# Moving the other batch's feed-forward norm copies, the attention norm and the softmax denominators between the last units of a head pair

## The chip, the cores and the metric

The kernel runs on the 8 NeuronCores of one Trainium2 chip. Each core computes two of the sixteen batches on its own; nothing is exchanged. The metric is the device time of the slowest core, in microseconds. Five engines of a core work here: TensorE (PE in the profile; PEld its weight loads), VectorE (DVE), ScalarE (ACT), GpSimd (POOL) and SyncE (SP, which only starts transfers). Each runs its own list of instructions in order and waits on semaphores that the others raise.

## The reference

```python
# x: 16 x 512 x 128; 16 heads of 64; 8 experts, top 2
x = x + 0.5 * ffn(layernorm(x))    # ffn 1: route, 8 experts, two are kept
x = x + attn(layernorm(x))         # rotary Q and K, causal softmax, values, output product
x = x + 0.5 * ffn(layernorm(x))    # ffn 2, same weights as ffn 1
return x
```

## The kernel before

All of a core's work stands in lists written by hand, one for each engine, with a prologue, a body and an epilogue. The body goes over the core's two batches (b is 0 and 1) and, in each, over eight **pairs** of heads (p is 0 to 7): sixteen steps of 10 to 14 us. The names "pair 1 of batch 0" and "step 1" mean the same here, and pair 0 of batch 1 is step 8.

In a step the scores of a pair are made in three **units**: unit 0 has the last tile of queries (512 keys wide), unit 1 the tiles of 384 and 128, unit 2 the tile of 256; each for two heads. The way of a unit is: scores on PE (L564), maxima on DVE (L1185, it also moves the scores to `probs` in SBUF), exponentials on ACT (L820), transposes on PE (L578), copies to `probsT` on ACT (L832), and the product with the values on PE (L601, once a pair, a step later). Scores go to five PSUM banks in turn, so that scores(p, 2) can only start when the copies of unit 0 of head 0 of the same pair are done, and scores(p, 1) when those of unit 2 of head 0 of the pair before are done.

`invert` on DVE takes the reciprocal of a pair's denominators (L1195, `inv_den`) and spreads it to 128x512 (L1198, `inv_wide`); it waits for the exponentials of the pair's unit 2. PE turns `inv_wide` (L614) in the step after, ACT copies it to `R` (L842), and DVE's `normalise` multiplies (L1210).

Beside this each step has products for pairs to come: Q and K of the pair after next (PE L535 to L539), rotated by DVE (L1142, L1143) and POOL (L1356 multiplies, L1362 adds). And it has further work in named slots (`mid`, `post`, `end`, `late`, in the table `EXTRAS`): `V` values (PE L413 to L416, copied by ACT L810), `Y1` and `Y2` experts of the first and second feed-forward part of the *other* batch (multiplied with the gates by DVE L1099 into `Z`, then summed by POOL L1376 to L1386), `O` the output product (PE L634, added by DVE L1242), and the norms. A norm is turned on PE (`T`, `T1`, `T2`: L434). For `T1` and `T2` DVE copies the turned bank to `xT_full` (L1011), ACT rounds that to `xT_hi` (L759), and DVE subtracts (`xT_lo`, L1018). For `T`, the attention norm, ACT (L761) and DVE read the bank itself. `L1` and `L2` are the routers' products (PE L444), copied by ACT (L765).

The units Q, K, V, Y, O, R (the turned denominators), T and L share two PSUM banks in turn, in the order of the table: each can only start when the unit two places before it has been read. `T1` counts as read when `xT_lo` is made. DVE's own table `VECTOR` places the norms' sums (`S`), their application (`A`, L998 and L1004, writing `xn`), the ranking of experts (`G`) and the gates (`P`).

## Time and profile before

| what | us |
|---|---|
| median of 3 runs (249.19, 250.47, 250.92) | 250.47 |
| the profiled execution, device time | 250.9 |
| its span on the slowest core (first to last instruction) | 249.1 |
| spans of the eight cores | 246.5 to 249.1 |
| PE busy in the span | 236.8 |
| DVE, ACT, POOL busy | 183.9, 158.4, 120.6 |

All times inside the execution are counted from the start of the slowest core's span (core 6). The profiled execution took 1.8 us more than that span. A matmul's end is modelled, so that a busy PE can still be held up a little; what can be read well is when a group starts and how long PE was idle ahead of it.

### The profile page before, as it was taken

The numbers are of one execution on the slowest core, as the hardware profiler recorded it, in microseconds if no ns is written. First come the engines' busy times: TensorE is split into PE (matmuls) and PEld (weight loads), VectorE is DVE, ScalarE is ACT, GpSimd is POOL, SyncE is SP. The second block draws the span as 40 slices with busy tenths as digits, with TensorE's granted clock in tenths as the row PEclk, the third lists the DMA queues.
The fourth block names the chain that finished last, engine by engine and source line by source line (L and its number), as shares of the span: only waits on it lengthen the run. The fifth ranks groups of instructions, "written<-read, shape, count | busy, mean of one in ns | idle before, by whom it ended". The sixth has DMA issues, their size and how long they took to land.

```text
span 249.1 us, 4477 instructions; the slowest of 8 cores (246.5 to 249.1 us)
## 1 busy us (share of the span) xinstructions
PE 236.8 (95%) x1432; PEld 157.1 (63%) x1432; DVE 183.9 (74%) x622; ACT 158.4 (64%) x488; POOL 120.6 (48%) x116
## 2 busy tenths in 40 slices
PE   7999999789999999989999999899999999999995
PEld 5777665456655758455766575555667665666865
DVE  2777899868966885988565649796674996645694
ACT  2257348486667366667678766878668478585473
POOL 1124747790949567855261705443816070224434
PEclk9999999997999999999999999999999999999999
DMA  5990000000000000000000000000000000000011
GB/s 115 328 319 27 0 0 1 3 0 1 0 3 1 0 3 1 1 0 3 0 3 0 0 4 0 1 0 3 0 1 3 0 0 3 1 0 4 0 32 53
DMA packets 4342, 5.69 MB, mean 23 GB/s; under 512 B 608, under 2 KB 2912, under 8 KB 4192
## 3 DMA queue, kind: packets, MB, share of 16 engines
q1 hardware_dynamic: 3616, 5.18, 6.7%
q10 hardware_dynamic: 704, 0.24, 0.4%
q8 instruction: 11, 0.18, 0.3%
q14 instruction: 11, 0.09, 0.1%
HBM read 4.89 MB, written 0.52 MB: 22 GB/s over the span
## 4 chain that ended last, share of the span: by engine, by line
PE 66%; DVE 12%; ACT 9%; POOL 5%; DMA 3%; issue 3%; SPq 1%; DVEq 0%; POOLq 0%
PE banks L564 14%; PE banks L578 12%; PE banks L601 11%; PE banks L634 6%; ACT probs L820 4%; PE banks L413 4%; DVE probs L1185 3%; PE banks L416 3%; DMA probsT<-in_L_ffn_Wo_dram 3%; PE banks L414 3%; PE banks L535 3%; PE banks L614 2%; PE banks L539 2%; PE banks L536 2%; DVE rot L1143 2%
## 5 line engine op out<-in xcount | busy, mean ns | idle before, releaser
L820 ACT ACTIVATE probs<-probs,negmax 128x512 f32<-128x512 f32 (+3 forms) x128 | 70.5, 555 | 21.9 <-DVE negmax L1185 21.9
L1185 DVE CUSTOM_DVE_ANT_0 probs<-banks,causal 128x512 f32<-128x512 f32 (+3 forms) x128 | 56.0, 486 | 30.9 <-PE banks L564 30.9
L832 ACT ACTIVATE probsT<-banks 128x512 f32<-128x512 f32 (+3 forms) x128 | 48.6, 435 | 31.5 <-PE banks L578 31.2
L1356 POOL TENSOR_TENSOR rot<-rot,tables 128x512 f32<-128x512 f32 x30 | 38.4, 1280 | 59.1 <-DVE rot L1143 57.9
L578 PEld LDWEIGHTS banks<-ident,probs 128*128 128x128 f32 x320 | 35.4, 142 | 30.1 <-issue 15.1
L564 PE MATMUL banks<-rot 64*128 64x512 f32 (+3 forms) x256 | 47.5, 470 | 3.5 <-ACT probsT L832 3.1
L578 PE MATMUL banks<-ident,probs 128*128 128x128 f32 x320 | 47.1, 282 | 0.1
L1362 POOL TENSOR_TENSOR rot<-rot 128x512 f32<-128x512 f32 x30 | 39.0, 1301 | 2.4
L601 PE MATMUL banks<-probsT,V 128*64 128x128 f32 (+3 forms) x256 | 38.2, 439 | 0.0
L564 PEld LDWEIGHTS banks<-rot 64*128 64x128 f32 x256 | 21.0, 187 | 20.5 <-ACT probsT L832 11.0
L820 ACT ACTIVATION_READ_ACCUMULATOR probs<-probs,negmax 128x1 f32 x128 | 24.6, 192 | 0.0
L601 PEld LDWEIGHTS banks<-probsT,V 128*64 128x64 f32 x256 | 15.8, 136 | 13.2 <-issue 10.6
L1376 POOL TENSOR_TENSOR Z<-Z 128x512 f32<-128x512 f32 x8 | 10.2, 1276 | 27.0 <-DVE Z L1099 26.9
L1143 DVE STREAM_SHUFFLE rot<-banks 128x512 f32<-128x512 f32 x30 | 22.1, 737 | 0.0
L1142 DVE TENSOR_TENSOR rot<-banks,tables 128x512 f32<-128x512 f32 x30 | 20.6, 686 | 0.0
L421 PE MATMUL banks<-zeros 128*128 128x512 f32 x48 | 14.9, 438 | 1.3 <-POOL zeros L1426 1.3
L535 PE MATMUL banks<-xT_hi,W_hi 128*128 128x512 f32 x32 | 15.3, 478 | 0.6 <-issue 0.4
L634 PEld LDWEIGHTS banks<-WoT,OT 128*128 128x128 f32 x128 | 15.1, 192 | 1.0 <-issue 0.8
L634 PE MATMUL banks<-WoT,OT 128*128 128x128 f32 x128 | 15.7, 276 | 0.0
L413 PE MATMUL banks<-M_hi,xT_hi 128*128 128x512 f32 x30 | 13.2, 441 | 0.5 <-ACT V L810 0.4
L539 PE MATMUL banks<-xT_lo,W_hi 128*128 128x512 f32 x32 | 12.8, 399 | 0.3 <-DVE xT_lo L1018 0.3
L810 ACT ACTIVATE V<-banks 128x512 f32<-128x512 f32 x16 | 9.5, 602 | 4.9 <-PE banks L416 4.9
(108 smaller groups left out, 342.4 us busy)
## 6 DMA issues: line engine op xcount, KB each, us to landing
wn<-in_L_attn_W_qkv_dram SPq DMA_DIRECT2D x1, 1024.0 KB, 9.9
probsT<-in_L_ffn_Wi_dram SPq DMA_DIRECT2D x2, 256.0 KB, 5.2
probsT<-in_L_ffn_Wo_dram SPq DMA_DIRECT2D x2, 256.0 KB, 7.7
wn<-in_L_attn_W_qkv_dram SPq DMA_DIRECT2D x1, 512.0 KB, 11.0
WoT<-in_L_attn_W_o_dram SPq DMA_DIRECT2D x1, 512.0 KB, 11.2
tables<-in_cos_q_dram SPq DMA_DIRECT2D x1, 256.0 KB, 8.1
tables<-in_sin_q_dram SPq DMA_DIRECT2D x1, 256.0 KB, 7.9
tables<-in_cos_k_dram SPq DMA_DIRECT2D x1, 256.0 KB, 8.1
```

What stands on the lines that cost most here:

```text
L413: pe.matmul(o, l_hi, r_hi, start=True, stop=False)
L535: pe.matmul(o, W_hi[:, w, cols], xT_hi[""][:, :], start=True, stop=False)
L564: mm = pe.matmul(unit_bank(pair, u, a)[:, at:at + n], rot[OWN[a], r, 0, q], rot[OWN[a], r, 2, 0:n], start=(i == UNITS[u][0]), stop=(i == U ...
L578: mm = pe.transpose(unit_bank(pair, u, a)[:, to:to + P], probs[:, a, at:at + P], ident[:, :])
L601: mm = pe.matmul(banks[a * DK:(a + 1) * DK, O_BANK, j * P:S], V[:, j, hd * DK:(hd + 1) * DK], probsT[:, a, j, j * P:S], start=(j == QT - 1 ...
L634: mm = pe.matmul(o[:, i * P:(i + 1) * P], OT[:, p, i * P:(i + 1) * P], WoT[:, p, :], start=(p == pairs[0] and (i == 0 or last and i == QT ...
L820: ex = act.activation(probs[:, a, cols], probs[:, a, cols], ACT.Exp, scale=-1.0, bias=negmax[:, a, i:i + 1], accum_out=den[:, p % 2, i, a: ...
L832: cp = act.activation(probsT[:, a, 0:i + 1, i * P:(i + 1) * P], of.rearrange("p (j c) -> p j c", c=P), ACT.Copy)
L1143: dve.stream_shuffle(rot[:, r, n + 1, :], o, mask=swap).then_inc(shared_read_dve, 1)
L1185: mx = dve.tensor_tensor_reduce(probs[:, a, cols], unit_bank(pair, u, a)[:, at:at + (i + 1) * P], causal[:, S - (i + 1) * P:S], -1.0, 3e38 ...
L1356: pool.tensor_tensor(rot[:, r, n + 1, :], rot[:, r, n + 1, :], tables[:, n + 1, :], ALU.mult).then_inc(sin_done, 1)
L1362: pool.tensor_tensor(rot[:, r, n, :], rot[:, r, n, :], rot[:, r, n + 1, :], ALU.add).then_inc(qk_sum, 1)
```

## The change: what it does

Nothing is added or taken away; the same instructions stand in another order, and some semaphores are counted in another way.

1. **T1 and T2.** `low` is split into `full` (the copy to `xT_full`) and `low` (the subtraction). The bank of a `T1` or `T2` is free once `full` is done. In batch 0 the `T1` of batch 1, turned at the end of pair 0, is no longer copied there: DVE copies it in pair 1 behind the maxima of unit 0, ACT rounds it behind the exponentials of unit 0, and DVE subtracts behind the maxima of unit 1.
2. **invert.** In pairs 0 and 1 of batch 0 and in the very last pair it keeps its place among the slots (that of pair 0 now stands in pair 1, behind `full`). In all others it stands behind the units of `late`.
3. **The attention norm of batch 1** in pair 5 of batch 0: DVE's sums stand ahead of the rotation of K, the application ahead of the maxima of unit 2. POOL first takes the root, waits until all of `xn` is there, and then does both halves of K's rotation.
4. **ACT's `end` slot** stands ahead of the exponentials of unit 2, from pair 2 of batch 0 on. The slots hold V7 in pair 2 of batch 0, and in batch 1 V4 in pair 0, V6 in pair 1 and L2 in pair 4.

```diff
@@ -169,7 +170,7 @@
-READER = {"V": "act", "R": "act", "L1": "act", "L2": "act"}
+READER = {"T1": "full", "T2": "full", "V": "act", "R": "act", "L1": "act", "L2": "act"}
@@ -405,7 +407,7 @@
         free = shared.free(*unit)
         if free:
-            pe.wait_ge(shared_read_act if free[0] == "act" else shared_read_dve, free[1])
+            pe.wait_ge({"act": shared_read_act, "dve": shared_read_dve, "full": full_done}[free[0]], free[1])
         return banks[:, shared.bank(unit[0], unit[1] + unit[2], unit[3] if len(unit) > 3 else 0), :]
     def split_product(o, l_hi, l_lo, r_hi, r_lo, low_parts=lambda: None):
@@ -422,7 +424,12 @@
     def both_parts(w, b, sh):
-        pe.wait_ge(shared_read_dve, shared.read["dve"]("T" + w, b, sh))
+        if w:
+            pe.wait_ge(low_done, routes("L" + w, b, sh))
+        else:
+            pe.wait_ge(shared_read_dve, shared.read["dve"]("T", b, sh))
     def turn(w, b, sh, warm=0):
@@ -892,6 +899,8 @@
                 copy_pt(b, sh, pp, 2)
             route_exps(b, p, "mid", first, last)
             exps(b, p, 0)
+            if first and p == 1:
+                high("1", b, 1)
             if started:
                 run(extras(p, "mid", first, last), b, first)
                 exps(b, p, 1)
@@ -908,10 +917,14 @@
             copy_pt(b, 0, p, 1, (0,))
             if not started:
                 run(extras(p, "post", first, last), b, first)
-            exps(b, p, 2)
+            if first and p < 2:
+                exps(b, p, 2)
             run(extras(p, "end", first, last), b, first)
+            if not (first and p < 2):
+                exps(b, p, 2)
             copy_pt(b, 0, p, 1, (1,))
-            run(extras(p, "late", first, last), b, first)
+            if started:
+                run(extras(p, "late", first, last), b, first)
     def epilogue():
         copy_pt(B - 1, 0, NPAIR - 1, 2)
@@ -1004,19 +1017,21 @@
             dve.tensor_scalar(xn[:, i, :], X[:, (b + sh) * QT + i, :], meanvar[:, i, 0:1],
                               rstd[:, i:i + 1], ALU.subtract, ALU.mult).then_inc(xn_done, 1)
-    def low(w, b, sh, between=lambda: None):
-
-        o = bank_of("T" + w, b, sh)
+    def full(w, b, sh):
+        dve.tensor_copy(xT_full[:, :], bank_of("T" + w, b, sh)).then_inc(full_done, 1)
+    def low(w, b, sh):
         if w:
-            dve.tensor_copy(xT_full[:, :], o).then_inc(full_done, 1)
-            between()
             dve.wait_ge(full_done, routes("L" + w, b, sh))
-            o = xT_full[:, :]
+            o, done = xT_full[:, :], low_done
+        else:
+            o, done = bank_of("T", b, sh), shared_read_dve
         dve.wait_ge(high_done, norms("T" + w, b, sh))
-        dve.tensor_tensor(xT_lo[w][:, :], o, xT_hi[w][:, :].bitcast(F32), ALU.subtract
-                          ).then_inc(shared_read_dve, 1)
+        dve.tensor_tensor(xT_lo[w][:, :], o, xT_hi[w][:, :].bitcast(F32), ALU.subtract).then_inc(done, 1)
     def rank_experts(w, b, sh):
@@ -1244,6 +1259,8 @@
     def run(units, b):
         for kind, sh, i in units:
             if kind[0] == "T":
+                if kind[1:]:
+                    full(kind[1:], b, sh)
                 low(kind[1:], b, sh)
             elif kind[0] == "Y":
                 weigh_experts(kind[1:], b, sh, i)
@@ -1297,22 +1315,31 @@
             nsh, pn = after(p, 2)
             started, more = not (first and p == 0), not (last and nsh)
+            opens_norm = p == NORM_PAIR and not last
             maxima(b, p, 0)
+            if first and p == 1:
+                full("1", b, 1)
+                invert(b, 0, 0)
             own(b, p, "a", first, last)
             if started and more:
                 rotate(b, nsh, pn, 0)
             run(extras(p, "mid", first, last), b)
             maxima(b, p, 1)
+            if first and p == 1:
+                low("1", b, 1)
             if not started:
                 rotate(0, 0, 1, 0)
             elif more:
+                if opens_norm:
+                    own(b, p, "b", first, last)
                 rotate(b, nsh, pn, 2)
-            own(b, p, "b", first, last)
+            if not opens_norm:
+                own(b, p, "b", first, last)
             own(b, p, "c", first, last)
             own(b, p, "d", first, last)
+            own(b, p, "n", first, last)
             maxima(b, p, 2)
             run(extras(p, "post", first, last), b)
-            own(b, p, "n", first, last)
             if started:
                 normalise(b, sh, pp, first)
             run(extras(p, "end", first, last), b)
@@ -1320,9 +1347,14 @@
             if not started:
                 rotate(b, nsh, pn, 0)
                 rotate(b, nsh, pn, 2)
-            invert(b, 0, p)
+            closing = last and p == NPAIR - 1
+            if started and (closing or first and p < 2):
+                invert(b, 0, p)
             own(b, p, "f", first, last)
-            run(extras(p, "late", first, last), b)
+            if started:
+                run(extras(p, "late", first, last), b)
+            if not (closing or first and p < 2):
+                invert(b, 0, p)
     def epilogue():
         finish_attention(B - 1, NPAIR - 1)
@@ -1455,7 +1487,12 @@
             elif more:
                 sum_rotated(b, nsh, pn, 0)
             run(extras(p, "mid", first, last), b)
-            if started and more:
+            if p == NORM_PAIR and not last:
+                roots(b, p, "b", first, last)
+                pool.wait_ge(xn_done, norms("T", b, 1) * QT)
+                sum_rotated(b, nsh, pn, 2)
+            elif started and more:
                 sum_rotated(b, nsh, pn, 2, lambda: roots(b, p, "b", first, last))
             for n in LOWER_WEIGHTS.get(p, ()) if first else ():
                 lower_weights(n)
```

DVE at the end of pair 0 of batch 0 and the start of pair 1 (L1143 is the rotation of pair 2's K; L1185 with 512 are the maxima of unit 0 of pair 1). Before:

```order
L1143 STREAM_SHUFFLE rot<-banks 128x512
L1195 RECIPROCAL inv_den<-den 128x8
L1198 COPY inv_wide<-inv_den 128x512
L1011 COPY xT_full<-banks 128x512
L1018 TENSOR_TENSOR xT_lo<-xT_full,xT_hi 128x512
L1185 ISA probs,negmax<-banks,causal 128x512
```

And now, where the same instructions have the lines L1158, L1210, L1213, L1022, L1034 and L1200:

```order
L1158 STREAM_SHUFFLE rot<-banks 128x512
L1200 ISA probs,negmax<-banks,causal 128x512
...
L1022 COPY xT_full<-banks 128x512
L1210 RECIPROCAL inv_den<-den 128x8
L1213 COPY inv_wide<-inv_den 128x512
L1157 TENSOR_TENSOR rot<-banks,tables 128x512
...
L1034 TENSOR_TENSOR xT_lo<-xT_full,xT_hi 128x512
L1157 TENSOR_TENSOR rot<-banks,tables 128x512
```

The maxima of unit 0 now stand ahead of all four; `invert` and `full` stand between them and the rotation of Q, and the subtraction between the maxima of unit 1 and the rotation of K.

ACT at the end of pair 2 of batch 0 (V6 and its `probsT` copy, then V7 and the exponentials of unit 2). Before:

```order
L810 ACTIVATE V<-banks 128x512
L832 ACTIVATE probsT<-banks 128x3x128
L832 ACTIVATE probsT<-banks 128x128
L820 ACTIVATE probs,den<-probs,negmax 128x256 x2
L810 ACTIVATE V<-banks 128x512
```

Now:

```order
L817 ACTIVATE V<-banks 128x512
L839 ACTIVATE probsT<-banks 128x3x128
L839 ACTIVATE probsT<-banks 128x128
L817 ACTIVATE V<-banks 128x512
L827 ACTIVATE probs,den<-probs,negmax 128x256 x2
```

The second value copy has gone ahead of the two exponentials.

DVE in pair 5 of batch 0, from behind the maxima of unit 1 to the first maxima of pair 6. Before:

```order
L1142 TENSOR_TENSOR rot<-banks,tables 128x512
L1143 STREAM_SHUFFLE rot<-banks 128x512
L958 MEMSET carrier 128x1
L976 BN_STATS stats<-X 128x6 x4
L983 MEMSET carrier 128x1
L985 BN_AGGR meanvar<-stats 128x2 x4
L989 TENSOR_SCALAR var_eps<-meanvar 128x4
L1185 ISA probs,negmax<-banks,causal 128x256
...
L1004 TENSOR_SCALAR xn<-X,meanvar,rstd 128x128 x4
L1210 TENSOR_TENSOR OT<-banks,R 128x512
L1195 RECIPROCAL inv_den<-den 128x8
L1198 COPY inv_wide<-inv_den 128x512
L1018 TENSOR_TENSOR xT_lo<-banks,xT_hi 128x512
```

Now:

```order
L989 BN_STATS stats<-X 128x6 x4
L996 MEMSET carrier 128x1
L998 BN_AGGR meanvar<-stats 128x2 x4
L1002 TENSOR_SCALAR var_eps<-meanvar 128x4
L1157 TENSOR_TENSOR rot<-banks,tables 128x512
L1158 STREAM_SHUFFLE rot<-banks 128x512
L1017 TENSOR_SCALAR xn<-X,meanvar,rstd 128x128 x4
L1200 ISA probs,negmax<-banks,causal 128x256
...
L1225 TENSOR_TENSOR OT<-banks,R 128x512
L1034 TENSOR_TENSOR xT_lo<-banks,xT_hi 128x512
L1210 RECIPROCAL inv_den<-den 128x8
L1213 COPY inv_wide<-inv_den 128x512
```

The sums passed the rotation, the application passed the maxima, and `invert` went behind the subtraction.

## Rows read from the trace of the kernel before

**Rows 1.** The page's first part: busy time and share of the span

```profile
PE 236.8 (95%) x1432; PEld 157.1 (63%) x1432; DVE 183.9 (74%) x622; ACT 158.4 (64%) x488; POOL 120.6 (48%) x116
```

**Rows 2.** The view of the cores: span and mean granted clock

```profile
core 0: 247.5 us, clock 1.000
core 1: 249.1 us, clock 0.993
...
core 6: 249.1 us, clock 0.993
```

**Rows 3.** Busy time by stretch on core 6; the column behind POOL is PE's granted clock

```profile
55.00:60.00 5.00, 5.00 (x19) 3.08 (x19) 3.21 (x11) 2.97 (x10) 1.52 (x2) 0.66 0.00 0
```

**Rows 4.** Timeline, pairs 0 to 1 of batch 0: start, us, engine, line [idle before <-releaser]

```profile
43.84 0.43 DVE L1198 COPY inv_wide<-inv_den 128x512 f32<-128x512 f32 x1
45.48 1.26 POOL L1356 TENSOR_TENSOR rot<-rot,tables 128x512 f32<-128x512 f32 x1
45.63 1.66 DVE L1018 TENSOR_TENSOR xT_lo<-xT_full,xT_hi 128x512 fp32r<-128x512 f32 x1 [0.77 <-ACT xT_hi L759]
45.85 1.14 PE L564 MATMUL banks<-rot 64*128 64x384 f32 x8 [1.08 <-ACT probsT L832]
47.21 0.68 DVE L1185 CUSTOM_DVE_ANT_0 probs<-banks,causal 128x512 f32<-128x512 f32 x1
47.39 0.47 PE L535 MATMUL banks<-xT_hi,W_hi 128*128 128x512 f32 x1 [0.41 <-issue]
49.67 0.54 DVE L1185 CUSTOM_DVE_ANT_0 probs<-banks,causal 128x384 f32<-128x384 f32 x1
51.49 0.60 PE L614 MATMUL banks<-ident,inv_wide 128*128 128x128 f32 x4
53.07 0.70 PE L564 MATMUL banks<-rot 64*128 64x256 f32 x4 [0.98 <-ACT probsT L832]
```

**Rows 5.** Timeline, end of pair 3: a spread of the inverse under a POOL instruction

```profile
83.61 1.26 POOL L1376 TENSOR_TENSOR Z<-Z 128x512 f32<-128x512 f32 x1 [2.29 <-DVE Z L1099]
83.92 1.25 DVE L1198 COPY inv_wide<-inv_den 128x512 f32<-128x512 f32 x1
```

**Rows 6.** Timeline, end of pair 2 of batch 0

```profile
70.96 0.51 PE L413 MATMUL banks<-M_hi,xT_hi 128*128 128x512 f32 x1 [0.42 <-ACT V L810]
71.86 1.13 PE L564 MATMUL banks<-rot 64*128 64x512 f32 x4
71.97 0.69 DVE L1099 TENSOR_TENSOR Z<-banks,gate 128x512 f32<-128x512 f32 x1 [0.25 <-PE banks L416]
72.74 1.28 POOL L1376 TENSOR_TENSOR Z<-Z 128x512 f32<-128x512 f32 x1 [3.49 <-DVE Z L1099]
```

**Rows 7.** Timeline, attention norm between pairs 5 and 6, and unit 2 of pair 6

```profile
109.85 1.01 PE L434 MATMUL banks<-ident,xn 128*128 128x128 f32 x4 [0.85 <-DVE xn L1004]
110.90 0.60 ACT L761 ACTIVATE xT_hi<-banks 128x512 fp32r<-128x512 f32 x1
111.60 0.69 DVE L1018 TENSOR_TENSOR xT_lo<-banks,xT_hi 128x512 fp32r<-128x512 f32 x1
112.20 0.68 DVE L1185 CUSTOM_DVE_ANT_0 probs<-banks,causal 128x512 f32<-128x512 f32 x1
118.86 0.70 PE L564 MATMUL banks<-rot 64*128 64x256 f32 x4
```

**Rows 8.** Timeline, T2 between pairs 1 and 2 of batch 1, and unit 2 of pair 2

```profile
159.78 0.66 PE L434 MATMUL banks<-ident,xn 128*128 128x128 f32 x4 [0.38 <-ACT V L810]
160.36 1.13 PE L564 MATMUL banks<-rot 64*128 64x512 f32 x4
161.20 0.63 ACT L759 ACTIVATE xT_hi<-xT_full 128x512 fp32r<-128x512 f32 x1 [0.44 <-DVE xT_full L1011]
162.54 0.68 DVE L1185 CUSTOM_DVE_ANT_0 probs<-banks,causal 128x512 f32<-128x512 f32 x1
168.44 0.70 PE L564 MATMUL banks<-rot 64*128 64x256 f32 x4
```

More of the change, by code:

```diff
@@ L109 @@
 FIRST_LOWER_WEIGHTS = (1, 2, 3)
+NORM_PAIR = 5
 LOWER_WEIGHTS = {1: (4,), 2: (5,)}
@@ L184, in __init__ @@
         self.ready = Counts(units)
-        self.read = {who: Counts([u for u in units if reader_of(u) == who]) for who in ("act", "dve")}
+        self.read = {who: Counts([u for u in units if reader_of(u) == who]) for who in ("act", "dve", "full")}
     def bank(self, *unit):
@@ L320, in build @@
                 asem(n) for n in ("shared_ready", "shared_read_act", "shared_read_dve"))
-            stats_done, agg_done, eps_done, rstd_done, xn_done, high_done, full_done = (
-                asem(n) for n in ("stats_done", "agg_done", "eps_done", "rstd_done", "xn_done", "high_done", "full_done"))
+            stats_done, agg_done, eps_done, rstd_done, xn_done, high_done, full_done, low_done = (
+                asem(n) for n in ("stats_done", "agg_done", "eps_done", "rstd_done", "xn_done", "high_done", "full_done",
+                                  "low_done"))
             g_top, g_cmp, g_mul, g_add, g_rank, g_take, g_tot, g_inv, g_pick, g_scaled, g_over = (
@@ L1270, in prologue @@
                         norm_apply("1", 0, 0)
+                        full("1", 0, 0)
                         low("1", 0, 0)
```

## The prediction, made before the changed kernel ran

> **What bounds the kernel.** I read the busy times first: PE is busy 236.8 of 249.1 us, the others much less [rows 1]. So only what keeps PE from starting can be won, about 12 us in all, much of it at the two ends. The view of the cores comes next: six cores take 246.5 to 247.5 us at full clock, cores 1 and 6 take 249.1 at a mean of 0.993 [rows 2]. On core 6 the loss is in one place: from 55 to 60 us the granted clock is 0.66 on average, so for about 3.4 us PE had 1.2 instead of 2.4 GHz [rows 3]. It costs 249.1 - 247.5 = 1.6 us against the slowest of the undisturbed cores, and these two cores set the time. Third the timeline, at the places the diff touches, for idle times of PE in brackets: 1.08, 0.41 and 0.98 us at pairs 0 to 1 [rows 4], 0.42 at the end of pair 2 [rows 6], 0.85 ahead of the attention norm [rows 7], 0.38 ahead of T2 [rows 8].
>
> One measure is needed for the rest. In a step DVE begins the maxima of unit 0, and the way from there (rotation of Q, maxima of unit 1, ACT's exponentials, its first copy) opens scores of unit 2. In pair 2 of batch 1 the maxima begin at 162.54 and scores of unit 2 at 168.44: 5.9 us, the shortest that full steps show, so I take it for the length of this way. PE, which began this step's scores at 160.36, had 8.1 us of own work up to there and came just then [rows 8]. In pair 6 of batch 0 it is 118.86 - 112.20 = 6.7: PE's own work is the longer way there, by 0.8 us [rows 7]. So a later start of a step's maxima costs nothing until some 0.8 to 1.1 us are used up.
>
> **Pairs 0 to 1 (T1).** Before, DVE is free of K's rotation at 43.7 (the reciprocal, 0.2 us, stands between it and 43.84), then does `inv_wide`, `xT_full`, waits 0.77 for ACT and makes `xT_lo`; the maxima of unit 0 begin at 47.21, those of unit 1 at 49.67, and scores of unit 2 at 53.07 after 0.98 us of idle PE [rows 4]. Meanwhile scores of unit 1 lacked 1.08 us because ACT's copy stood behind `xT_hi`, and K's product 0.41 because the bank counted as read only with `xT_lo` [rows 4]. Now the maxima begin at 43.7; two of them take 1.2 (49.67 - 47.21 less a rotation of 1.24), `xT_full` 0.6: 45.5. The reciprocal takes 0.2, so `inv_wide` comes up at 45.7. POOL is then in its product for K, which ran from 45.48 to 46.74 [rows 4]; it may begin 0.1 earlier, since nothing takes its port. The trace shows what that does: under a POOL instruction that began 0.3 before it, `inv_wide` took 1.25 us and not 0.43, ending 0.3 after POOL's [rows 5], and `xT_lo` took 1.66 and not 0.69 [rows 4, 7]. So `inv_wide` ends at about 46.9, the rotation of Q at 48.1, and the maxima of unit 1 begin at 48.1 instead of 49.67. From there the way is the same 3.4 us (53.07 - 49.67): scores of unit 2 at 51.5 instead of 53.07, **1.6 us earlier**. PE itself no longer waits at scores of unit 1 nor at K: the idle time saved up to `inv_wide`'s turn at 51.49 is 1.08 + 0.41 = 1.5, with small matters 1.7, so it ends that turn at 50.4 and idles 1.1 us. `xT_lo` itself, now between the maxima of unit 1 and the rotation of K, is 0.7 to 1.7 us long and hidden: DVE has from 49.5 to the scores' end at 52.1 for it and 1.2 of rotation. Bounds: 2.4 if `inv_wide` is not held up (then all comes 0.8 earlier, and PE's arrival is the limit), 1.2 if POOL holds DVE twice. I take 1.6, since the row is of the same instruction.
>
> The Trainium skill says of this port (SBUF: State Buffer, Who interferes with whom) that a copy between SBUF operands can take a second port pair that GpSimd also needs, and that the later one of the two is blocked until the other is done. The rows agree, 1.25 for 0.43 us; by a rule of plain sharing the copy would be short and the sum would be that of the first rival.
>
> **The clock.** The loss on cores 1 and 6 came after 0.98 us of idle PE, followed by the scores of unit 2 (64 rows of the array), four transposes and the router's products of 8 columns [rows 3, 4]. In my reckoning the same list follows an idle time of 1.1 us. So I expect the loss to stay, on one core or another. The Trainium skill adds (TensorE: Matmul & The Clock Gate, The HAM clock gate) that the gate is set by how busy the array has been, at moments not tied to a kernel's start; two cores of eight in this trace agree.
>
> **Pair 2 (V7).** The second expert product waited for V7's copy, 0.42 us [rows 6]. The copy now runs as soon as V7 is there, ahead of the exponentials of unit 2. These are turned only behind the next step's scores of unit 0, 1.1 us of PE [rows 6], which covers their delay. PE gains 0.4. Against it: `invert` is now behind both products into `Z`. The second one starts POOL's sum (72.74 behind 71.97 + 0.69 [rows 6]), and `inv_wide` comes right after it and is held for POOL's 1.28. The maxima of pair 3 then begin at 71.97 - 0.4 + 0.7 for the product, 0.2 for the reciprocal and 1.3 for the held copy, 73.8, and + 5.9 = 79.7, where PE arrives at 71.86 - 0.4 + 8.1 = 79.5. Of 0.4 some 0.2 may be lost; I take **0.4**, bounds 0.1 and 0.6. The value copies of batch 1 find no waiting PE except at T2, and the router copy moves 0.2 us ahead on ACT, hidden behind PE.
>
> **The attention norm.** PE waits 0.85 for `xn` and then turns it slowly (1.01 against 0.66 at T2 [rows 7, 8]). With sums and root a rotation (1.24 us) earlier and POOL waiting, `xn` is ready before PE: scores of pair 6 begin 1.2 earlier. But ACT reaches `xT_hi` at 110.90 behind exponentials that nothing moves, `xT_lo` follows at 111.60, PE's third product of Q needs it, and `invert` now comes after it: 0.65 us more before the maxima, 112.9 instead of 112.20 [rows 7]. 112.9 + 5.9 = 118.8, against 118.86 now. So the 1.2 are given back within the step: **0.05**, bounds 0 and 0.6. POOL's rotation of pair 7's K ends over 1 us later, but is read a step later.
>
> **T2.** The turn waits 0.38 for V6's copy [rows 8], which now goes ahead of the exponentials. But `xT_hi` then comes behind them, behind the copies and V7, bound by ACT's own queue and at best 0.2 before 161.20; `xT_lo` ends 1.3 after it, 162.3, and `invert` (done before in DVE's free time ahead of the turn) now stands behind it, 0.65 us: maxima at 162.9 instead of 162.54. PE had no room there [rows 8], so scores of unit 2 come **0.3 later**; bounds 0.4 earlier, 0.7 later.
>
> **The other deferred inverses.** In nine more steps `invert` goes behind an `O` or `Y` unit or stays where it was. It waited for the exponentials while such units could be done, so DVE ends at the same time or 0.25 later, within the 0.8. In pair 6 of batch 1, where no products of Q and K cover, DVE stood at the inverse for exponentials while a `Z` product was ready; I count 0.15 won, as an estimate between 0 and the 0.6 of the spread itself.
>
> **Sum.** -1.6 - 0.4 - 0.05 + 0.3 - 0.15 = -1.9 us on the span of 249.1: 247.2. The execution takes 1.8 more, 249.0 for the profiled one at 250.9. The median of the runs is 0.4 lower, so I predict **248.6 us**, 0.75% below 250.47. For this case, with the bounds, 247.6 to 250.0.
>
> **Rivals.** *First: the clock loss goes too.* Idle times of 1.08 and 0.41 vanish, and if `inv_wide` falls into a gap between POOL's instructions, the third shrinks to 0.3. For it: the stretch as a whole is denser, and 0.98 us of idle was enough on two cores only. Against: the POOL row of 45.48. Then the slowest core is an undisturbed one, 1.6 lower: 248.6 - 1.6 = 247.0 us; with the shorter idle time 246.4. *Second: the gains are given back.* After pair 1 the work on DVE and ACT is no shorter, and each step's maxima have only about 1 us of room. If the deferred inverses and their POOL waits use it up in three or four steps, 0.4 each, 1.9 shrinks to 0.4: 250.1. *Third, slower.* The mechanism is the same, from the point at which `invert` ends over 1.1 us after a step's scores of unit 0. It costs 0.65, or 1.5 with POOL's lock, in each step where it stands last on DVE. If there is no room at all in five of the eleven steps with units ahead of it, at 0.9 each, that is +4.5 - 1.9 = 2.6 us: 253.1. What speaks against it is the idle DVE ahead of maxima and the 0.8 us of pair 6 [rows 7]. That the change does not do what it says can be left out, since the order of the instructions shows each move.
>
> **How the numbers follow.** The forecast has 0.53, the first rival 0.30, the second 0.12, the third 0.05. The range for 8 in 10 reaches from 246.4, the lower figure of the first rival, to 250.3, just past the second. A measurement of this kernel can tell about 1% from no change, which is 247.97 and 252.97 us. Faster by over 1%: nearly all of the first rival and an eighth of the forecast, 0.36; slower by over 1%: 0.04; within 1%: 0.60.
>
> **What would show it.** Right: maxima of unit 0 of pair 1 near 43.7 and of unit 1 near 48.1; `inv_wide` of pair 0 at 1.2 us; PE idle 1 us ahead of scores of unit 2 of pair 1 and nowhere else there; one or two cores at 0.993; V7 and T2 without their waits; the attention norm's turn without a wait, but scores of unit 2 of pair 6 no more than 0.1 earlier relative to pair 5. Wrong: `inv_wide` at 0.43 in pair 0, all cores at 1.000, or PE idle ahead of unit 2 in pairs 3, 6 or 10.

## The result, and the profile of the changed kernel

| | before | changed |
|---|---|---|
| median, us (four executions each, beside one another) | 250.69 | 247.29 |
| ratio, 95% interval | | 0.9867 [0.9838, 0.9896] |
| the same, ten more of before and four of the changed kernel | 250.85 | 247.22, 0.9857 [0.9837, 0.9877] |
| profiled execution, its slowest core's span | 250.9, 249.1 | 247.42, 245.6 |

The change takes 3.4 us, 1.3%, with an interval wholly beyond 1%. 248.6 was predicted: the time lies in the range for 8 in 10, but the likeliest case went down to 247.6 only, and of the chances 0.60 stood on "within 1%" and 0.36 on what came. Six executions of the experiments, two each of before, e3 and e9, had the cores of one die at a mean clock of 0.82 to 0.97 and took 21 to 31 us longer; no figure here includes them. Below, a core is **hit** when its mean clock is 0.993, and undisturbed otherwise. The page of the changed kernel [rows 1] and its view of the cores [rows 2]:

```profile
PE 236.1 (96%) x1432; PEld 157.4 (64%) x1432; DVE 182.9 (74%) x622; ACT 158.6 (65%) x488; POOL 120.7 (49%) x116
```

```profile
core 0: 244.8 us, clock 1.000
core 1: 245.0 us, clock 1.000
core 2: 245.6 us, clock 0.993
core 3: 245.4 us, clock 0.998
```

Busy times are nearly as before (PE 0.7 us less). The gain is idle time of PE, and one thing more: core 2 is hit, but ends only 0.2 us behind an undisturbed one, where a hit core had ended 1.6 behind the next. Its clock was at the lower level from 53 to 56 us, the same place in the program as [rows 3]:

```profile
50.00:53.00 3.00, 2.46 (x18) 2.07 (x19) 1.84 (x6) 2.58 (x9) 2.65 (x3) 0.96 0.00 0
53.00:56.00 3.00, 3.00 (x12) 1.95 (x10) 2.35 (x7) 1.84 (x7) 1.51 (x2) 0.50 0.00 0
56.00:59.00 3.00, 3.00 (x15) 1.70 (x17) 2.75 (x8) 2.03 (x7) 0.00 (x0) 0.97 0.01 3
```

The timeline of core 2 at the places of [rows 4], as start, duration, engine, line, and in brackets the idle time ahead and what ended it. This core began its first scores at 31.96 us and core 6 of before at 32.90, so add 0.94 to compare.

```profile
42.68 0.67 DVE L1200 CUSTOM_DVE_ANT_0 probs<-banks,causal 128x512 f32<-128x512 f32 x1
43.76 1.14 PE L571 MATMUL banks<-rot 64*128 64x384 f32 x8
44.41 1.29 POOL L1388 TENSOR_TENSOR rot<-rot,tables 128x512 f32<-128x512 f32 x1
44.72 1.26 DVE L1213 COPY inv_wide<-inv_den 128x512 f32<-128x512 f32 x1
47.14 0.53 DVE L1200 CUSTOM_DVE_ANT_0 probs<-banks,causal 128x384 f32<-128x384 f32 x1
48.95 0.60 PE L621 MATMUL banks<-ident,inv_wide 128*128 128x128 f32 x4
50.54 0.70 PE L571 MATMUL banks<-rot 64*128 64x256 f32 x4 [0.99 <-ACT probsT L839]
```

Scores of unit 1 no longer wait. The copy to `inv_wide` is held by POOL, 1.26 us, and scores of unit 2 wait 0.99. End of pair 2 [rows 6]:

```profile
66.89 0.60 ACT L817 ACTIVATE V<-banks 128x512 f32<-128x512 f32 x1
67.83 0.39 PE L415 MATMUL banks<-M_hi,xT_hi 128*128 128x512 f32 x1
69.48 1.28 POOL L1408 TENSOR_TENSOR Z<-Z 128x512 f32<-128x512 f32 x1 [2.77 <-DVE Z L1114]
69.55 1.50 DVE L1213 COPY inv_wide<-inv_den 128x512 f32<-128x512 f32 x1
70.97 0.68 DVE L1200 CUSTOM_DVE_ANT_0 probs<-banks,causal 128x512 f32<-128x512 f32 x1
```

The product of the expert starts without a wait, and the deferred copy is held for 1.50 us right ahead of the maxima. The attention norm [rows 7]:

```profile
104.17 0.70 PE L571 MATMUL banks<-rot 64*128 64x256 f32 x4
105.73 0.60 PE L441 MATMUL banks<-ident,xn 128*128 128x128 f32 x4
107.55 0.61 ACT L768 ACTIVATE xT_hi<-banks 128x512 fp32r<-128x512 f32 x1
108.31 0.47 PE L542 MATMUL banks<-xT_hi,W_hi 128*128 128x512 f32 x1 [0.29 <-ACT xT_hi L768]
109.10 0.43 DVE L1213 COPY inv_wide<-inv_den 128x512 f32<-128x512 f32 x1
109.44 0.68 DVE L1200 CUSTOM_DVE_ANT_0 probs<-banks,causal 128x512 f32<-128x512 f32 x1
115.31 0.70 PE L571 MATMUL banks<-rot 64*128 64x256 f32 x4
```

The turn is quick and not waited for. From the maxima to scores of unit 2 it is 5.87 us, the 5.9 of the prediction. T2 [rows 8]:

```profile
155.68 0.60 PE L441 MATMUL banks<-ident,xn 128*128 128x128 f32 x4
158.81 0.43 DVE L1213 COPY inv_wide<-inv_den 128x512 f32<-128x512 f32 x1
159.16 0.68 DVE L1200 CUSTOM_DVE_ANT_0 probs<-banks,causal 128x512 f32<-128x512 f32 x1
165.02 0.70 PE L571 MATMUL banks<-rot 64*128 64x256 f32 x4 [0.68 <-ACT probsT L839]
```

The turn's wait is gone, and one of 0.68 stands ahead of unit 2, where there was none.

**A ledger.** On undisturbed cores the times from one unit's scores to the next's agree within 0.04 us from core to core, but for five single gaps, so that two kernels can be subtracted gap by gap. This table has, from one undisturbed core of each kernel, how much longer or shorter than before the gap was that ends at the scores named. All gaps between first scores and pair 7 of batch 1 that differ by more than 0.06 stand here. "p2 u2" is unit 2 of pair 2; the kernels alone are the first four experiments, and an empty cell is a gap that did not change.

| gap ends at | changed | T1 alone | inverse alone | norm alone | values alone |
|---|---|---|---|---|---|
| batch 0, p1 u1 | -1.16 | -1.14 | | | |
| p1 u2 | -0.42 | -0.44 | | | |
| p2 u2 | +0.18 | +0.22 | | | |
| p3 u0 (V7) | -0.70 | | | | -0.70 |
| p3 u2 | +0.15 | | +0.16 | | |
| p6 u0 (norm) | -1.39 | | +0.17 | -1.39 | |
| p6 u1 | +0.78 | | | +0.78 | |
| p6 u2 | +0.15 | | | | |
| batch 1, p2 u0 (T2) | -0.60 | | | | -0.60 |
| p2 u2 | +0.73 | | +0.55 | | +0.53 |
| p6 u2 | -0.26 | | -0.26 | | -0.26 |
| sum | -2.5 | -1.4 | +0.6 | -0.6 | -1.0 |

### The profile page after: what moved, and what is told of

Same layout as the page of the kernel before. It is cut to its first block, busy times and chain, and to the rows that moved or that the text cites. A ratio compares the mean times of both kernels' runs of the same rounds, so it can differ in the third digit from the quotient of the medians.

```text
span 245.6 us, 4477 instructions; the slowest of 8 cores (244.5 to 245.6 us)
## 1 busy us (share of the span) xinstructions
PE 236.1 (96%) x1432; PEld 157.4 (64%) x1432; DVE 182.9 (74%) x622; ACT 158.6 (65%) x488; POOL 120.7 (49%) x116
## 4 chain that ended last, share of the span: by engine, by line
PE 66%; DVE 14%; ACT 12%; issue 4%; POOL 3%; DVEq 0%; POOLq 0%
PE banks L571 13%; PE banks L585 12%; PE banks L608 10%; PE banks L641 6%; ACT probs L827 6%; DVE probs L1200 4%; PE banks L415 4%; PE banks L418 3%; PE banks L416 3%; PE banks L423 3%; ACT probsT L839 2%; PE banks L542 2%; PE banks L621 2%; DVE rot L1158 2%; DVE rot L1157 2%
## 5 line engine op out<-in xcount | busy, mean ns | idle before, releaser
L1200 DVE CUSTOM_DVE_ANT_0 probs<-banks,causal 128x512 f32<-128x512 f32 (+3 forms) x128 | 55.9, 483 | 24.6 <-PE banks L571 24.6
L1158 DVE STREAM_SHUFFLE rot<-banks 128x512 f32<-128x512 f32 x30 | 22.0, 735 | 0.0
```

What stands on the lines that cost most here:

```text
L1158: dve.stream_shuffle(rot[:, r, n + 1, :], o, mask=swap).then_inc(shared_read_dve, 1)
L1200: mx = dve.tensor_tensor_reduce(probs[:, a, cols], unit_bank(pair, u, a)[:, at:at + (i + 1) * P], causal[:, S - (i + 1) * P:S], -1.0, 3e38 ...
```

## The experiments

In each comparison the kernel before ran beside, at a median of 250.8. "Undisturbed" and "slowest" are medians over the executions of a kernel: of the spans of undisturbed cores, and of the largest span of an execution.

| kernel | us | ratio, 95% | undisturbed | slowest | cores hit |
|---|---|---|---|---|---|
| before (35 executions) | 250.8 | | 247.2 | 249.0 | 55 of 280 |
| changed (8, both sets) | 247.3 | as above | 244.8 | 245.5 | 11 of 64 |
| e1 T1 alone | 249.24 | 0.9935 [0.9920, 0.9950] | 245.85 | 247.45 | 6 of 32 |
| e2 inverse alone | 251.47 | 1.0011 [0.9994, 1.0028] | 247.7 | 249.65 | 19 of 80 |
| e3 norm alone | 250.15 | 0.9967 [0.9948, 0.9986] | 246.6 | 248.3 | 8 of 56 |
| e4 values alone | 249.75 | 0.9952 [0.9937, 0.9967] | 246.0 | 247.95 | 5 of 32 |
| e5 changed, inverse late in pair 1 | 247.15 | 0.9837 [0.9808, 0.9865] | 244.5 | 245.3 | 0 of 32 |
| e6 changed, start shifted | 249.88 | 0.9953 [0.9927, 0.9979] | 246.45 | 247.55 | 4 of 48 |
| e7 changed, inverse before T2 | 247.88 | 0.9868 [0.9837, 0.9899] | 244.7 | 246.05 | 12 of 32 |
| e8 e5 and e7 together | 246.6 | 0.9823 [0.9795, 0.9852] | 244.2 | 244.75 | 0 of 32 |
| e9 no inverse deferred | 247.03 | 0.9838 [0.9819, 0.9858] | 244.05 | 245.05 | 0 of 32 |
| e10 before, inverse late in pair 1 | 248.77 | 0.9926 [0.9899, 0.9953] | 245.75 | 246.95 | 0 of 32 |

### The four parts alone

Each is the kernel before with one numbered part of the change; the inverse of pair 0, which moves into pair 1, goes with part 1 in e1 and stays in e2. e2 and e4 are, at their core:

```diff
-                            invert(b, 0, p)
+                            closing = last and p == NPAIR - 1
+                            if closing or first and p < 2:
+                                invert(b, 0, p)
                             own(b, p, "f", first, last)
                             run(extras(p, "late", first, last), b)
+                            if not (closing or first and p < 2):
+                                invert(b, 0, p)
```

```diff
-                            exps(b, p, 2)
+                            if first and p < 2:
+                                exps(b, p, 2)
                             run(extras(p, "end", first, last), b, first)
+                            if not (first and p < 2):
+                                exps(b, p, 2)
```

e1 has the lines of the diff with `full`, `low_done` and `high("1", b, 1)`; e3 those with `NORM_PAIR` and `opens_norm`, and `own(b, p, "n", ...)` ahead of the maxima.

> The kernel before with part 1 alone (full and low split, banks of T1 and T2 free after full, T1 of batch 1 and the inverse of pair 0 handled in pair 1). Theory (each part acts where the traces show it): on undisturbed cores scores of unit 2 of pair 1 come 1.6 us earlier, nothing later gives it back, spans 244.9 to 245.9 instead of 246.5 to 247.5. The clock loss stays in number (one or two cores in most executions) but moves, with the earlier stretch, from the cores whose prologue is longest (scores of pair 0 at 32.9 us) to those whose prologue is shortest (31.9), so the time falls by 1.6 + 1.0 = 2.6 us, ratio 0.990. Rival (the loss costs less or is gone because PE is denser from 42 to 50 us): the same time, but the core that loses is again one of long prologue, or none does. Second rival (the loss is independent of all this): ratio 0.9935.

> The kernel before with the inverses alone behind the last units (from pair 2 of batch 0 on). Theory: it pays nothing by itself. At T2 (pair 1 to 2 of batch 1) the maxima come 0.65 us later and so do scores of unit 2, at pair 5 to 6 the 0.65 fits into the 0.8 of room, in pair 6 of batch 1 some 0.2 are won: sum +0.4 us, ratio 1.0 to 1.004. Rival (a ready unit no longer stands behind the wait for exponentials, so DVE gains in every step): 0.5 us or more faster, ratio 0.998 or less.

> The kernel before with the attention norm's move alone (sums ahead of K's rotation, application ahead of the maxima of unit 2, POOL waits for xn). Theory: scores of pair 6 begin 1.2 us earlier, of which about 0.8 is kept at scores of unit 2 since here the inverse is still done before xT_lo: ratio 0.997. Rival of the prediction (all is given back behind xT_hi): 0.05 us, ratio 1.000.

> The kernel before with the end slot ahead of the exponentials alone, from pair 2 of batch 0 on. Theory: 0.42 us at pair 2 of batch 0 and 0.2 at T2, where xT_hi comes 0.2 earlier and the inverse is not in the way: 0.6 us, ratio 0.9975. Rival (PE's wait moves to the delayed exponentials): no change, ratio 1.000, and PE idle ahead of transposes of unit 2.

T1 alone takes 1.4 from the undisturbed cores and 1.6 from the time, the values 1.0 to 1.2, the norm 0.6 to 0.7; the deferred inverse gives no gain, it costs 0.5 to 0.6 on undisturbed cores. e2 and e3 came as expected. e4 gained about twice the 0.6 expected. e1 shortened the undisturbed cores as expected, but not the time: it gave 0.9935, the figure of its second rival (a loss that is independent of the change), where 0.990 was expected. The core hit in its profile was no early one, its first scores began at 33.04 us.

The product of the four ratios is 0.9866, and the whole has 0.9867; so close an agreement is luck, since with the quotient of the medians for e2, 1.0026, the product is 0.988. The ledger is the better sum: the parts have -2.4 and the whole -2.5. The parts meet in T2, where two delays of 0.55 and 0.53 make 0.73 together; at pair 6 of batch 1, where either part removes the same wait of 0.19 us; and at pair 6 of batch 0, where the inverse's 0.17 at unit 0 gives way to 0.15 at unit 2. Two rows at T2, scores of unit 2 in e4 and then in the changed kernel with its inverse put back ahead (e7), show the 0.2 us that the inverse's place is worth against the 0.68 above:

```profile
165.59 0.70 PE L564 MATMUL banks<-rot 64*128 64x256 f32 x4 [0.45 <-ACT probsT L832]
```

```profile
164.38 0.70 PE L571 MATMUL banks<-rot 64*128 64x256 f32 x4 [0.46 <-ACT probsT L839]
```

### The inverse of pair 0 moved behind the maxima of unit 1

```diff
                             if first and p == 1:
                                 full("1", b, 1)
-                                invert(b, 0, 0)
 ...
                             if first and p == 1:
-                                low("1", b, 1)
+                                invert(b, 0, 0)
 ...
                                 normalise(b, sh, pp, first)
+                            if first and p == 1:
+                                low("1", b, 1)
```

> The changed kernel with one more move in pair 1 of batch 0: the inverse of pair 0 stands behind the maxima of unit 1 instead of ahead of Q's rotation, and the subtraction of T1 behind normalise instead of behind the maxima of unit 1. Theory (the copy to inv_wide, held 1.26 us by POOL, is on the way to scores of unit 2): maxima of unit 1 begin 1.4 us earlier, PE's idle 0.99 us ahead of scores of unit 2 falls below 0.2, spans of undisturbed cores 244.0, and since no idle time is left there no core loses its clock: time 245.9 us. Rival A (something else is as late: K's rotation, the turned denominators): 0.3 us or less. Rival B (the clock loss comes from the router's products and short transposes alone, not from the idle time): undisturbed spans fall by 0.8, but in most executions a core still has 0.993.

Timeline of core 0, pairs 1 and 2 (first scores at 32.58):

```profile
46.36 0.53 DVE L1200 CUSTOM_DVE_ANT_0 probs<-banks,causal 128x384 f32<-128x384 f32 x1
47.95 1.35 DVE L1213 COPY inv_wide<-inv_den 128x512 f32<-128x512 f32 x1
50.09 0.70 PE L571 MATMUL banks<-rot 64*128 64x256 f32 x4
52.12 1.77 DVE L1034 TENSOR_TENSOR xT_lo<-xT_full,xT_hi 128x512 fp32r<-128x512 f32 x1
57.33 0.68 DVE L1200 CUSTOM_DVE_ANT_0 probs<-banks,causal 128x512 f32<-128x512 f32 x1
63.19 0.70 PE L571 MATMUL banks<-rot 64*128 64x256 f32 x4 [0.96 <-ACT probsT L839]
```

The inverse is held here too (1.35 us), but behind the maxima, so scores of unit 2 come 1.07 us sooner than in the changed kernel, without a wait. Of this 0.85 is lost again: the low part now delays the maxima of pair 2, and PE waits 0.96 ahead of *its* unit 2. The undisturbed cores gain 0.3 only, where 0.8 was expected, and the time is 247.15 and not 245.9. But no core is hit, which speaks against rival B. The time hardly shows it, because the changed kernel's hit cores cost it so little.

### The inverse ahead of T2, and both

```diff
-                            if started and (closing or first and p < 2):
+                            early = closing or first and p < 2 or last and p == 1
+                            if started and early:
                                 invert(b, 0, p)
 ...
-                            if not (closing or first and p < 2):
+                            if not early:
```

> The changed kernel with the inverse of pair 1 of batch 1 back ahead of T2. Theory: PE's idle time of 0.68 us ahead of scores of unit 2 of pair 2 of batch 1 falls to 0.1 to 0.2, and all behind it comes 0.5 us earlier: ratio to the changed kernel 0.998. Rival (DVE waits for xT_hi there anyway, so the place of the inverse does not matter): no change.

> The two moves of the runs before together (inverse of pair 0 behind the maxima of unit 1 and T1's subtraction behind normalise; inverse of pair 1 of batch 1 ahead of T2). Theory: they add, 0.9 + 0.5 us on undisturbed cores and no clock loss: 245.4 us. Rival: with the first a loss stays: 246.2 us.

The gap at T2 falls from +0.73 to +0.53, as in e4: 0.2 us, where 0.5 was expected, since 0.46 of the wait stays. In the time of e7 nothing of it is seen: 12 of 32 cores were hit, and in three of four executions the slowest core was one of them. With both moves no core is hit, and the time is 246.6, the best of all kernels here, though 1.2 above what the two expected gains would have made. The cores of e7 and of e8:

```profile
core 3: 245.4 us, clock 0.993
core 4: 246.1 us, clock 0.993
core 5: 246.2 us, clock 0.993
core 6: 245.0 us, clock 1.000
```

```profile
core 2: 244.6 us, clock 1.000
core 3: 244.5 us, clock 1.000
core 4: 244.2 us, clock 1.000
```

### The start shifted

```diff
-WARM_SCORES = 1
+WARM_SCORES = 9
```

> The changed kernel with 8 more warming products ahead of the first scores (WARM_SCORES 9 instead of 1); all after them should come about 1.4 us later, and nothing else changes. Theory (which cores lose their clock is a matter of when the idle stretch comes, and the cores hit before the change were those of the longest prologue): the loss is again on cores whose first scores are about 1 us later than on the earliest ones, the slowest core gains the shift and 0.7 to 1.0 us on top: time 249.3 to 249.8 us. Rival (the change has made the loss itself cheaper): the time rises by the shift alone, 248.7 us or less, and the hit core lies within 0.8 us of the others.

Eight more warm-up products ahead of the first scores start everything 1.6 us later, and the undisturbed cores end 1.65 later. Four of 48 cores are hit, at 248.0 to 248.1, again 1.6 above the undisturbed. The time rose by 2.6, the shift and 1.0 more, just above the 249.3 to 249.8 expected and far from the rival's 248.7. But the slowest core rose by 2.05 only: in three of the six executions the time lies 2.3 to 2.8 above the slowest span, and not the usual 1.8; the cause stays open. No core of the profiled execution was hit, so when the hit cores started isn't known. The shift gives no gain, and this rate alone is too small a count to tell what it depends on.

### No inverse deferred, one move on the kernel before, and the changed kernel again

e9 is e5 with every other inverse back in its place, `if started: invert(b, 0, p)` ahead of `own(b, p, "f", ...)`. e10 is the kernel before with one move:

```diff
                             maxima(b, p, 1)
+                            if first and p == 1:
+                                invert(b, 0, 0)
 ...
-                            invert(b, 0, p)
+                            if started:
+                                invert(b, 0, p)
```

> The changed kernel with the inverse of pair zero of batch zero behind the maxima of pair one's second unit and the low part of the other batch's norm behind pair one's normalising, and with no other inverse moved (all from pair two on in their old place, ahead of the late work). By the ledger of steps the deferred inverses cost 0.15 at pair three, 0.15 at the attention norm and 0.21 at the other batch's second norm, and their 0.26 at pair fourteen also comes from the value copy alone: undisturbed cores 243.9 (0.3 below those of the run with both), time 246.3, ratio 0.981 to 0.982, and no core with a clock loss. Rival: the 0.26 at pair fourteen needs the deferred inverse, and the cores end at 244.1 to 244.2, 246.6.

> The kernel before with one move: the inverse of pair zero of batch zero behind the maxima of pair one's second unit. PE's first wait of 1.1 us in pair one (for the low part of the turned norm) stays or shrinks by the inverse's 0.4 us; the second (0.98 us, for the exps of that unit) may go, as the DVE has the maxima earlier. If the clock loss hangs on the second wait alone, no core shows it and the slowest core falls from 249.0 to about 247.2, time 249.0; if the first wait is enough for it, one core in five still shows it and the time is 250.3 to 250.8.

> The changed kernel once more, unaltered, in more executions and beside fresh runs of the kernel before. So far 24 of 96 cores of kernels that are alike up to pair two show the clock loss in pair one (changed kernel 4 of 32), and the cores that showed it in the changed kernel were those whose first scores started earliest. Theory A (which core loses the clock is chance, and the changed kernel's four executions were lucky): the slowest core stands some 1.4 us above the undisturbed 244.8 in most executions, time 247.6 to 248.1, ratio 0.988 to 0.990. Theory B (the changed schedule moves the loss onto early cores): the time stays at 247.3, ratio 0.986 to 0.987, with slowest cores at 245.5 to 245.7.

e9: the gaps of +0.15 at pairs 3 and 6 are gone, the -0.26 stays, and the undisturbed cores end at 244.05, 0.15 ahead of e8, so the gaps went as expected. The time did not: 246.3 was expected, 247.03 came. Between 246.6 and 247.0 the executions don't decide.

e10, on core 0:

```profile
44.77 1.14 PE L564 MATMUL banks<-rot 64*128 64x384 f32 x8 [0.52 <-ACT probsT L832]
49.29 0.43 DVE L1198 COPY inv_wide<-inv_den 128x512 f32<-128x512 f32 x1
49.31 1.54 POOL L1365 TENSOR_TENSOR rot<-rot 128x512 f32<-128x512 f32 x1
51.10 0.70 PE L564 MATMUL banks<-rot 64*128 64x256 f32 x4 [0.54 <-ACT probsT L832]
```

Its two waits of 1.08 and 0.98 us are 0.52 and 0.54, no core is hit, and 2.1 us are gone from the time, as expected: one moved call brings as much as part 1 of the change (1.6 us).

e11 confirms the time. It speaks for the second of the two readings that were put down for it, as far as eight executions go; the next section says what stays open.

**Which cores are hit.** For each profiled core I took when its first scores began, and whether the gap from scores(1, 2) to scores(2, 0) was 3.99 us or 5.2 to 5.5. The loss in this gap is 1.2 to 1.5 us in every kernel, and stands nowhere else on all these cores but one, hit before its first scores. What is left of it at the end differs: 1.5 us in the order of before, but 1.3 in that of the changed kernel (on all seven profiled cores hit there, e1 and e7 among them), since on such a core the maxima no longer delay unit 2 of pair 2 (its gap is 5.73 us on core 2 of the changed kernel, 5.91 on core 0). Counted are cores hit in that gap:

| first scores | order of before in pair 1 (before, e2, e3, e4) | order of the changed kernel (it, e11, e7, e1) | inverse late in pair 1 (e5, e8, e9, e10) |
|---|---|---|---|
| before 32.1 us | 0 of 6 | 4 of 4 | 0 of 4 |
| 32.1 to 32.6 | 0 of 15 | 0 of 12 | 0 of 19 |
| later | 6 of 11 | 3 of 16 | 0 of 9 |

## Where the prediction held and where it failed, step by step

**The forecast's terms**, against the ledger:

- *T1, -1.6.* Every time of it came as worked out: with the 0.94 us added, maxima of unit 0 at 43.62 (43.7), of unit 1 at 48.08 (48.1), scores of unit 2 at 51.48 (51.5), `inv_wide` 1.26 us (1.2), and 1.0 us of idle PE (1.1). Up to there it is -1.58. Not foreseen were +0.18 to +0.22 at unit 2 of pair 2, which the sum had at nothing, so -1.4 remains.
- *V7 and pair 2, -0.4.* It was -0.70 + 0.15 = -0.55. The spread held by POOL cost the 0.15 that was put at 0.2. The wait of 0.42 was worth 0.70, which was mis-sized by taking the number in brackets for the price; the section on the hardware takes the 0.70 apart.
- *Attention norm, -0.05.* **This failed**: it was -1.39 + 0.78 + 0.15 = -0.46. I took 110.90 for the time at which ACT's queue reaches `xT_hi`. But [rows 7] have the slow turn end at 109.85 + 1.01 = 110.86: the copy waited for PE. Counted from scores(5, 2), it starts 3.38 us behind them now (107.55 - 104.17), and 3.63 before. And `invert` moved the maxima by 0.57, not 0.65. So these start 0.34 later, not 0.7, and the 5.9 us way does the rest.
- *T2, +0.3.* It was -0.60 + 0.73 = +0.13, by the mechanism named: no room ahead of unit 2. The 0.38 us of the turn were worth 0.60, as at V7.
- *Other inverses, -0.15.* It was -0.26, all at pair 6 of batch 1. But e4 and e9 have the same -0.26 without a deferred inverse, so the cause that I gave is not the only one.

Together -2.5 for -1.9. The largest error is the norm's, 0.4 us. The low bounds of the terms, added up, would have reached 245.9; the 247.6 of the likeliest case was narrower than its own terms. Part 2, taken by itself (without the inverse of pair 0), is the one loss in the change; with it wholly undone (e9) the ledger is 0.3 better than that of e8, the medians of the undisturbed cores 0.15.

**The clock's term failed too.** I let the loss stay, and it did, on 11 of 64 cores, after 1.0 us of idle PE. But I let its *cost to the slowest core* stay as well. Before, 32 of 35 executions had a hit core, and the slowest stood 1.8 us above the undisturbed. In the changed kernel 6 of 8 had one, and the slowest stood 0.7 above. The table by first scores shows why: before, the hit cores were among the latest, whose late start was added to the loss. With pair 1 shorter, the cores with the earliest start are hit in all four cases seen, and their lead (0.7 us on core 2 of the changed kernel) pays half of the loss. The spans say the same of the executions without a profile: a core that starts like the others and loses 1.3 would end at 246.1, and all eleven hit cores of the changed kernel ended at 244.9 to 245.9. That the pairing turned is shown, for this kernel; that it is worth all of 1.1 us is not. e1 and e7 have the same order up to pair 2, and in them the slowest stood 1.6 and 1.35 above. Over the sixteen executions of this order the median is 1.1, so 0.7 us of the 3.4 can be put down to the hit cores: 0.2 to the loss that is 1.3 and no longer 1.5 at the end, 0.5 to which cores are hit. 2.5 go to the ledger, and some 0.2 to 0.4 stay open, most simply as chance in which cores were hit.

The Trainium skill says (TensorE: Matmul & The Clock Gate, The HAM clock gate) that the gate doesn't start anew with a kernel. That some cores of one program are hit and others not agrees; that the latest cores were hit in one order and the earliest in the other shows that the loss isn't independent of when a core starts.

**The rivals.** The first gave 247.0 if the loss went; the time came near it by luck, since the loss stayed. Its mechanism is real, though, and one move away: the second wait of pair 1 is the condition in these kernels. In e1 the first wait is gone and the second stays: hits. In e10 both are about 0.5: none. In e5 none is in pair 1 and one of 0.96 in pair 2: none. So an idle time of 1 us isn't enough by itself, in these kernels it had to stand ahead of unit 2 of pair 1, where the router's small products follow. Which of those is needed wasn't tried. The second rival, all given back, was partly so, mainly at two places (+0.78 and +0.73), and the third, slower, didn't come.

**What would show it.** Of the signs for being right, "the attention norm no more than 0.1 earlier" did not come, and one of those for being wrong did: PE is idle ahead of unit 2 in pair 10, for 0.68 us. One or two cores at 0.993 was right in four of eight executions; two had none and two had three.

## What to carry to other kernels

- Where each step has a chain of its own across engines, take the starts of one landmark per step from an undisturbed core of each kernel and subtract gap by gap. It gave the parts to some 0.03 us here, when the whole could only be told to 1 us.
- Before saying that a step starts when its own engine's queue lets it, check whether another engine's work ends just then. 110.86 beside 110.90 was in the rows.
- With a loss that strikes a fifth of the cores, the slowest of eight has it nearly always (in 31 of 35 executions of before). Its price is the loss plus how late the struck cores are.
- Defer a spread between SBUF buffers behind what the next engine waits for, but not to where POOL works on SBUF.

## What the runs showed of the hardware

- The copy `inv_wide`, 0.43 us alone, took 1.26, 1.50 and 1.35 us when it began 0.1 to 0.3 us behind a POOL instruction. In e10 it began 0.02 ahead of one: it took 0.43, and POOL's 1.54 instead of 1.28. The Trainium skill's rule (SBUF: State Buffer, Who interferes with whom) is an exclusive lock that blocks the later of the two. The rows agree in both directions, though POOL lost 0.26 us and not the copy's whole 0.43.
- PE's idle time in brackets understates a wait. Removing 0.42, 0.38 and 0.85 us of it gained 0.70, 0.60 and 1.39. At the end of pair 2, on core 0 before and then changed:

```profile
68.37 0.39 PE L416 MATMUL banks<-M_hi,xT_lo 128*128 128x512 f32 x1
69.19 0.50 PE L413 MATMUL banks<-M_hi,xT_hi 128*128 128x512 f32 x1 [0.42 <-ACT V L810]
69.52 0.40 PE L414 MATMUL banks<-M_lo,xT_hi 128*128 128x512 f32 x1
```

```profile
67.00 0.39 PE L418 MATMUL banks<-M_hi,xT_lo 128*128 128x512 f32 x1
67.23 0.39 PE L415 MATMUL banks<-M_hi,xT_hi 128*128 128x512 f32 x1
67.47 0.39 PE L416 MATMUL banks<-M_lo,xT_hi 128*128 128x512 f32 x1
```

The product now starts 0.23 us behind the one before it, 0.16 ahead of that one's end in the record; before, it was 0.82. That is 0.59, the 0.42 and the lost overlap. The next one follows after 0.24 and not 0.33, another 0.09. At the norm the turn took 1.01 us for 0.60, in which it may also have waited for `xn`.
- Single cores lost 0.4 to 0.7 us at pair 3 of batch 0 at full clock, in e5, e6 and e9, and one lost 0.3 at pair 6 of batch 1 in the kernel before. The cause stays open.
